# Turned squares through HBM: one transfer out and four back, in place of sixteen inside SBUF

## The chip, the cores and the metric

The kernel runs on one core of one Trainium2 chip. The metric is the device time of one execution in microseconds (us). Three runs of the kernel before took 966.94 to 967.55 us, with a median of 967.31 us.

The engines are TensorE (PE; its weight loads are shown apart as PEld), VectorE (DVE), ScalarE (ACT), GpSimd (POOL) and SyncE (SP). SP computes nothing here: it issues the DMA transfers, in program order, and waits for semaphores in between.

## The reference

Two graph layers work on 4096 nodes with 128 features and one dense 4096x4096 matrix `adj`. The first averages over neighbours, the second is a Chebyshev recurrence of five terms.

```python
A1 = alpha * adj + (1 - alpha) * I                  # layer 0
y  = relu((A1 @ x) / A1.sum(axis=1)[:, None] @ W.T + b)
x  = layernorm(x + y)
t0, t1 = x, adj @ x                                 # layer 1
for _ in range(2, 5):
    t_next = 2.0 * (adj @ t1) - t0
    t0, t1 = t1, t_next
x  = layernorm(x + sum(coeff[k] * t_k @ theta[k]))
```

So `adj`, 64 MB in float32, is needed for five products one after the other.

## The kernel before

**Tiling.** The nodes are cut into 8 blocks of 512 columns. A piece of `adj` is 256 x 512 numbers (128 partitions x 1024, 512 KB). For every piece ACT rounds the float32 numbers to a high part `a_hi` (line 455) and DVE takes the rest, `a_lo` (line 623). TensorE multiplies three times for each half of a piece: high by high, low by high, high by low (lines 918 to 920). The right-hand side, `v`, is split in the same way into `v_hi` and `v_lo`.

**Sweeps and rows.** There are five sweeps over `adj`, one for each product, and each has eight steps `g`, one for each block of 512 result columns, called rows here. `g` counts through, so that rows 8 to 31 are the middle sweeps. Their pieces are mostly used twice while they are in SBUF: once for the sweep's own product (bank `p_cur`), and two pieces later for the product of the sweep after it (bank `p_next`), as far as the `v` of that sweep is known by then. A row in the middle sweeps therefore ends with its result being turned into a new `v` block, and the next row's last `p_next` products ask for that very block.

**How a row's result becomes a new v.** The result is `vt`, with features on partitions. The product wants nodes on partitions, so each 128x128 tile has to be transposed. For 18 rows (those with `g % 8` from 1 to 6 in the middle sweeps, `by_queue`) this is done without TensorE, in these steps:

1. DVE joins the result into `vt` (line 647).
2. DVE transposes 32x32 squares in place into `squares`, one half of `nat` (line 855).
3. SP moves the squares to where they belong, into `tiles`, the other half of `nat`: `move_squares`, 16 transfers inside SBUF of 16 KB each (line 366), whose runs are 32 numbers, 128 bytes.
4. ACT makes `v_hi` of `tiles` (line 577), and DVE `v_lo` (line 720). This pair is called "land" in the order.

The rows are named by `k = 0..17` below, in their order; `k = 0` is row 9.

**What sets the order.** `plan_order` writes one list of steps by hand-set distances, and every engine walks through it. The split of a piece stands four pieces ahead of its product (`AHEAD`), in ACT's and DVE's programs alike. "land" stands nine positions behind the row's end, or directly before the first product that asks for it, whichever is earlier. SP issues one raw load for each piece, into 8 slots (`RAW_SLOTS`); before a load it waits until the slot's old piece has been split. `move_squares(g)` stands in SP's program at a fixed piece, `steps[g]["last"] + RAW_SLOTS + AHEAD + 1`; while SP waits or issues there, no raw load is issued. There is one `squares` and one `tiles` buffer: the next row's transpose waits until the move before has landed, and the next move until `v_lo` has been made of the one before.

Of the kernel before, what the change touches and what calls it, by code (L numbers as in the profile page):

```python
# [171 lines left out]
CLOSING_LAST = [(0, "deg"), (1, "w"), (1, "dev"), (1, "rstd"), (1, "norm"), (4, "turn"), (5, "first")]  # L172


def graph_layers(nc, a_pieces, a_nodes, x_nat, x_t, alpha, w_t, b, theta, out):
    pieces, steps = plan_pieces()
    order = plan_order(pieces, steps)
    made_by = {(st["s"] + 1, st["n"]): st["g"] for st in steps}
# [45 lines left out]
    with ExitStack() as ctx:  # L224
# [74 lines left out]
        v_hi_ready, v_lo_ready = sem("v_hi_ready"), sem("v_lo_ready")  # L299
        first_done = sem("first_done")  # L300
        stored = [sem(f"stored{q}") for q in range(2)]
        squares_turned, landed = sem("squares_turned"), sem("landed")
        term_hi, term_lo, term_used = sem("term_hi"), sem("term_lo"), sem("term_used")
        final_hi, final_lo = sem("final_hi"), sem("final_lo")
        theta_hi, theta_lo = sem("theta_hi"), sem("theta_lo")
# [4 lines left out]
        def col(n):  # L310
            return slice(n * BLK, (n + 1) * BLK)
# [2 lines left out]
            return slice(n * BLK + t * P, n * BLK + (t + 1) * P)  # L314


        squares, tiles = nat[:, 0, :], nat[:, 1, :]
        SQ = 32

        def t4(t):  # L320
            return slice(t * P, (t + 1) * P)
# [32 lines left out]
        @block.sync  # L354
        def _(sp):
            def move_squares(g):

                k = queue_at[g]
                sp.wait_ge(squares_turned, k + 1)
                if k == 0:  # L360
                    sp.wait_ge(turned, turned_due[NB])
                else:
                    sp.wait_ge(v_lo_ready, queue_rows[k - 1] + 1)
                for p in range(P // SQ):
                    for c in range(P // SQ):
                        sp.dma_start(  # L366
                            tiles[c * SQ:(c + 1) * SQ, :].rearrange("i (t f) -> i t f", t=MT)[:, :, p * SQ:(p + 1) * SQ],
                            squares[p * SQ:(p + 1) * SQ, :].rearrange("i (t n) -> i t n", t=MT)[:, :, c * SQ:(c + 1) * SQ],
                        ).then_inc(landed, 16)

            for i, pc in enumerate(pieces):
                for g in queue_rows:
                    if i == steps[g]["last"] + RAW_SLOTS + AHEAD + 1:
                        move_squares(g)
                if i >= RAW_SLOTS:
                    old = pieces[i - RAW_SLOTS]
                    if old["s"] == 0 and not old["by_node"]:
                        sp.wait_ge(summed, in_sum[i - RAW_SLOTS])
                    if old["direct"]:
                        sp.wait_ge(direct_used, old["at"] + 1)  # L380
                    else:
                        sp.wait_ge(hi_ready, old["at"] + 1)
                        sp.wait_ge(lo_ready, old["at"] + 1)
                if i == 0:
                    sp.dma_start(raw[:, 0, 0:BLK], a_pieces[pc["n"], pc["m"], 0, :, 0:BLK]).then_inc(raw_first, 16)
                    sp.dma_start(raw[:, 0, BLK:PW], a_pieces[pc["n"], pc["m"], 0, :, BLK:PW]).then_inc(raw_in[0], 16)
                    continue
                if pc["g"] == 0 and pc["part"] == 0:
                    sp.dma_start(yt[:, col(pc["m"])], x_nat[pc["m"]]).then_inc(x_in[pc["m"]], 16)
                sp.dma_start(raw[:, i % RAW_SLOTS, :], a_pieces[pc["n"], pc["m"], pc["part"]]).then_inc(raw_in[i % RAW_SLOTS], 16)  # L390
                if i == 4:
                    sp.dma_start(al[:, 0:1], alpha.to_broadcast([P, 1])).then_inc(al_in, 16)
                if i == 8:
                    sp.dma_start(wt[:], w_t).then_inc(w_in, 16)
                    sp.dma_start(bb[:], b.to_broadcast([P, P])).then_inc(b_in, 16)
                    sp.dma_start(th[:], theta).then_inc(th_in, 16)
                if pc["s"] == 0 and i == steps[pc["g"]]["first"] + 9:

                    sp.dma_start(vt[:, 0, col(pc["n"])], x_t[pc["n"]]).then_inc(xt_in[pc["n"]], 16)
            for q in range(2):  # L400
                t = TPH * q + 1
                sp.wait_ge(tile_dve, q + 1)
                sp.dma_start(out[steps[LAST]["n"], :, t, :], nat[:, ln_index(LAST) % 2, t4(t)]).then_inc(tile_stored, 16)
# [32 lines left out]
        def _(act):  # L436
# [88 lines left out]
            for kind, i in order:  # L525
                if kind == "cur":
                    if i + AHEAD < len(pieces):
                        split_hi(i + AHEAD)
                    if i in term_split:
                        term_high(term_split[i])  # L530
                    if i in final_split:
                        final_high(final_split[i])
                    if i == theta_split:
                        act.wait_ge(theta_ready, 1)
                        act.wait_ge(w_done, NB)
                        act.wait_ge(deg_done, NB)
                        nc.scalar.activation(th_split[:, 0, :, :], th[:, 0:K - 1, :], ACT.Copy).then_inc(theta_hi, 1)
                    if i in node_due:
                        sum_nodes(*node_due[i])
                    pc = pieces[i]  # L540
                    if pc["s"] == 0 and i == steps[pc["g"]]["last"] - 4:

                        act.wait_ge(xt_in[pc["n"]], 16)
                        if pc["g"] == 0:
                            act.wait_ge(alpha_ready, 1)
                        nc.scalar.activation(vt[:, 0, col(pc["n"])], vt[:, 0, col(pc["n"])], ACT.Copy,
                                             scale=al[:, 1:2]).then_inc(x_scaled, 1)
                    continue
                if kind == "next":
                    g = pieces[i]["g"]  # L550
                    if i == steps[g]["next_last"] and part[g] < PLAIN_PARTS:
                        copy_part(g)
                    continue
                g = i
                s, n = steps[g]["s"], steps[g]["n"]
                q = ln_index(g)
                if kind == "tail":
                    finish(g)
                elif kind == "dev":
                    deviation(q)  # L560
                elif kind == "norm" and s == 0:
                    normalise(q, nat[:, q % 2, :])
                elif kind == "norm":
                    if g >= FINAL + 2:
                        act.wait_ge(stored[q % 2], 16 * ((g - FINAL) // 2))
                    normalise(q, p_out[q % 2])
                    act.wait_ge(nat_ready, MT * (q + 1))
                    act.dma_start(out[n], nat[:, q % 2, :].rearrange("p (t f) -> p t f", t=MT)).then_inc(stored[q % 2], 16)
                elif kind == "turn" and s == 0:
                    act.wait_ge(turned, turned_due[g])  # L570
                    nc.scalar.copy(yt[:, col(n)], p_turn[:]).then_inc(vt_copied, 1)
                elif kind == "first":
                    act.wait_ge(first_done, g + 1)
                    nc.scalar.activation(v_hi[:, 1, col(n)], p_first[:], ACT.Copy).then_inc(v_hi_ready, 1)
                elif kind == "land":
                    act.wait_ge(landed, 16 * (P // SQ) ** 2 * (queue_at[g] + 1))
                    nc.scalar.activation(v_hi[:, (s + 1) % 2, col(n)], tiles, ACT.Copy).then_inc(v_hi_ready, 1)  # L577
                elif kind == "turn" and s < SWEEPS - 1 and g not in queue_at:
                    act.wait_ge(turned, turned_due[g])
                    nc.scalar.activation(v_hi[:, (s + 1) % 2, col(n)], p_turn[:], ACT.Copy).then_inc(v_hi_ready, 1)  # L580
# [5 lines left out]
        def _(dve):  # L586
# [129 lines left out]
            def split_v_lo(g):  # L716
                s, n = steps[g]["s"], steps[g]["n"]
                dve.wait_ge(v_hi_ready, g + 1)
                src = p_first[:] if s == 0 else tiles if g in queue_at else p_turn[:]
                nc.vector.tensor_tensor(v_lo[:, (s + 1) % 2, col(n)], src,  # L720
                                        v_hi[:, (s + 1) % 2, col(n)].bitcast(F32), ALU.subtract).then_inc(v_lo_ready, 1)

# [73 lines left out]
            for kind, i in order:  # L796
# [51 lines left out]
                elif kind == "turn" and g in queue_at:  # L848
                    k, s, n = queue_at[g], steps[g]["s"], steps[g]["n"]
                    dve.wait_ge(joined, g + 1)  # L850
                    if k == 0:
                        dve.wait_ge(turned, turned_due[NB])
                    else:
                        dve.wait_ge(landed, 16 * (P // SQ) ** 2 * k)
                    nc.vector.transpose(squares, vt[:, s % 2, col(n)]).then_inc(squares_turned, 1)
                elif kind in ("first", "land") or kind == "turn" and g >= NB:
                    split_v_lo(g)

# [234 lines left out]
```

## Time and profile before

| | |
|---|---|
| median of 3 runs | 967.31 us |
| profiled execution | 970.31 us |
| its span, first to last instruction | 968.1 us |
| mean granted TensorE clock | 0.996 |
| PE busy | 949.5 us, 98% |
| DVE busy | 694.7 us, 72% |
| ACT busy | 499.3 us, 52% |
| the 288 small transfers of `move_squares` | 16 KB each, 1.9 us from issue to landing (median) |

The profiled execution is one run of its own: it took 3.0 us more than the median of the runs, and 2.2 us of it lie outside the span. All positions in the trace are us from the span's start. In a timeline row the last number in brackets is the idle time of the engine before that instruction, and the instruction that ended it. A matmul's start is what to read: one starts each 0.23 us at full clock while the shown duration, 0.39 us, overlaps the next one.

### The profile page before, as it was taken

How to read it: one execution, taken by the hardware profiler on the slowest of the kernel's cores; microseconds unless marked ns; L12 is line 12 of the kernel's file. 1: busy time of each engine (PE TensorE's matmuls, PEld its weight loads, DVE VectorE, ACT ScalarE, POOL GpSimd, SP SyncE). 2: the span in 40 equal slices, each digit the busy share in tenths (PEclk: the TensorE clock that was granted, in tenths of full speed). 3: DMA queues.
4: the chain of work that ended last, by engine and by line, in shares of the span. 5: the costliest groups of instructions: out<-in, count | busy, mean ns of one | idle time of the engine just before them, and what ended most of it. 6: DMA issues, size and time to landing. Idle time of an engine off the chain costs nothing.

```text
span 968.1 us, 13116 instructions
## 1 busy us (share of the span) xinstructions
PE 949.5 (98%) x4164; PEld 756.8 (78%) x4164; DVE 694.7 (72%) x856; ACT 499.3 (52%) x620; POOL 32.6 (3%) x43
## 2 busy tenths in 40 slices
PE   7999999999999899999999999999999999999998
PEld 3466778888887688888887888888788888888887
DVE  5999989998986555555575665555766555588996
ACT  1266566656555354443454443444444443567884
POOL 0111011010110000000000000000000000000000
PEclk9999999999999899999999999999999999999999
DMA  9998989887775556764755755765476664869993
GB/s 342 407 370 313 344 311 353 288 326 242 239 231 164 167 188 227 246 224 125 288 190 166 282 200 190 282 225 180 160 277 227 244 220 128 285 215 315 403 409 112
DMA packets 112401, 244.61 MB, mean 253 GB/s; under 512 B 49232, under 2 KB 53840, under 8 KB 112336
## 3 DMA queue, kind: packets, MB, share of 16 engines
q1 hardware_dynamic: 104544, 227.39, 67.0%
q0 software_dynamic: 3520, 14.16, 4.0%
q10 hardware_dynamic: 4272, 2.23, 0.8%
q8 instruction: 37, 0.61, 0.3%
q14 instruction: 28, 0.23, 0.1%
HBM read 236.91 MB, written 2.10 MB: 247 GB/s over the span
## 4 chain that ended last, share of the span: by engine, by line
PE 90%; SPq 3%; DMA 3%; DVE 1%; ACT 1%; issue 1%; ACTq 0%; DVEq 0%
PE p_cur L918 17%; PE p_cur L920 16%; PE p_cur L919 16%; PE p_next L918 10%; PE p_next L920 10%; PE p_next L919 10%; PE p_cur L903 5%; SPq L366 3%; DMA raw<-a_pieces 2%; PE p_first L1001 1%; PE p_rows L956 1%; PE p_turn L990 1%; PE p_deg L967 1%; DMA nat<-nat 1%; PE p_cur L941 1%
## 5 line engine op out<-in xcount | busy, mean ns | idle before, releaser
L623 DVE TENSOR_TENSOR a_lo<-raw,a_hi 128x1024 fp32r<-128x1024 f32 x377 | 457.0, 1235 | 188.7 <-ACT a_hi L455 181.9
L455 ACT ACTIVATE a_hi<-raw 128x1024 fp32r<-128x1024 f32 x377 | 386.9, 1054 | 269.3 <-PE p_next L920 246.3
L918 PE MATMUL p_cur<-a_hi,v_hi 128*128 128x512 f32 x740 | 295.2, 399 | 0.4 <-issue 0.4
L920 PE MATMUL p_cur<-a_hi,v_lo 128*128 128x512 f32 x740 | 289.2, 391 | 0.0
L919 PE MATMUL p_cur<-a_lo,v_hi 128*128 128x512 f32 x740 | 288.7, 390 | 0.0
L918 PE MATMUL p_next<-a_hi,v_hi 128*128 128x512 f32 x448 | 178.8, 399 | 6.2 <-DVE v_lo L720 6.2
L920 PE MATMUL p_next<-a_hi,v_lo 128*128 128x512 f32 x448 | 175.1, 391 | 0.0
L919 PE MATMUL p_next<-a_lo,v_hi 128*128 128x512 f32 x448 | 174.9, 390 | 0.0
L918 PEld LDWEIGHTS p_cur<-a_hi,v_hi 128*128 128x128 f32 x740 | 139.3, 188 | 32.1 <-issue 3.6
L919 PEld LDWEIGHTS p_cur<-a_lo,v_hi 128*128 128x128 f32 x740 | 139.3, 188 | 31.1 <-issue 2.6
L920 PEld LDWEIGHTS p_cur<-a_hi,v_lo 128*128 128x128 f32 x740 | 139.1, 188 | 29.6
L616 DVE TENSOR_TENSOR col_sum<-col_sum,raw 128x1024 f32<-128x1024 f32 x85 | 103.7, 1220 | 3.8 <-DMA raw<-a_pieces 2.6
L918 PEld LDWEIGHTS p_next<-a_hi,v_hi 128*128 128x128 f32 x448 | 84.5, 189 | 26.0 <-ACT v_hi L577 6.5
L919 PEld LDWEIGHTS p_next<-a_lo,v_hi 128*128 128x128 f32 x448 | 84.6, 189 | 18.2 <-issue 1.2
L920 PEld LDWEIGHTS p_next<-a_hi,v_lo 128*128 128x128 f32 x448 | 84.4, 188 | 17.9
L903 PE MATMUL p_cur<-raw,yt 128*128 128x512 f32 x156 | 72.7, 607 | 6.1 <-DMA yt<-x_nat 5.0
L903 PEld LDWEIGHTS p_cur<-raw,yt 128*128 128x128 f32 x156 | 29.3, 193 | 38.1 <-issue 25.1
L500 ACT ACTIVATE nodes<-nodes 128x1024 f32<-128x1024 f32 (+3 forms) x28 | 28.6, 1022 | 31.6 <-DMA nodes<-a_nodes 31.6
L720 DVE TENSOR_TENSOR v_lo<-nat,v_hi 128x512 fp32r<-128x512 f32 x18 | 12.5, 692 | 44.2 <-ACT v_hi L577 44.2
L577 ACT ACTIVATE v_hi<-nat 128x512 fp32r<-128x512 f32 x18 | 11.4, 633 | 62.9 <-DMA nat<-nat 62.9
L428 POOL DMA_DIRECT2D nodes<-a_nodes x28 | 15.2, 544 | 189.2 <-ACT nodes L500 189.2
L647 DVE SCALAR_TENSOR_TENSOR vt<-p_cur,vt 128x512 f32<-128x512 f32 x27 | 18.5, 685 | 0.6 <-PE p_cur L920 0.6
(127 smaller groups left out, 399.4 us busy)
## 6 DMA issues: line engine op xcount, KB each, us to landing
raw<-a_pieces SPq DMA_DIRECT2D x415, 512.0 KB, 5.6
nodes<-a_nodes POOLq DMA_DIRECT2D x12, 512.0 KB, 5.7
nodes<-a_nodes POOLq DMA_DIRECT2D x8, 640.0 KB, 7.1
nat<-nat SPq DMA_DIRECT2D x288, 16.0 KB, 1.9
vt<-x_t SPq DMA_DIRECT2D x8, 256.0 KB, 6.2
yt<-x_nat SPq DMA_DIRECT2D x7, 256.0 KB, 10.7
out<-nat ACTq DMA_DIRECT2D x7, 256.0 KB, 9.3
nodes<-a_nodes POOLq DMA_DIRECT2D x4, 384.0 KB, 6.2
```

The lines of the kernel that those rows point to most:

```text
L366: sp.dma_start(tiles[c * SQ:(c + 1) * SQ, :].rearrange("i (t f) -> i t f", t=MT)[:, :, p * SQ:(p + 1) * SQ], squares[p * SQ:(p + 1) * SQ, ...
L428: pool.dma_start(nodes[:, :node_cols(g)], a_nodes[t, :, start:start + node_cols(g)]).then_inc(nodes_in, 16)
L455: nc.scalar.activation(a_hi[:, slot(i), :], raw[:, i % RAW_SLOTS, :], ACT.Copy).then_inc(hi_ready, 1)
L500: nc.scalar.activation(some, some, ACT.Copy, accum_out=node_sum[:, g % 2, t:t + 1]).then_inc(nodes_summed, 1)
L616: nc.vector.tensor_tensor(col_sum[:], col_sum[:], raw[:, i % RAW_SLOTS, :], ALU.add).then_inc(summed, 1)
L623: nc.vector.tensor_tensor(a_lo[:, slot(i), :], raw[:, i % RAW_SLOTS, :], a_hi[:, slot(i), :].bitcast(F32), ALU.subtract).then_inc(lo_ready, 1)
L647: ins = nc.vector.scalar_tensor_tensor(out=dst, in0=src, scalar=TWICE[s], in1=dst, op0=ALU.mult, op1=ALU.add)
L720: nc.vector.tensor_tensor(v_lo[:, (s + 1) % 2, col(n)], src, v_hi[:, (s + 1) % 2, col(n)].bitcast(F32), ALU.subtract).then_inc(v_lo_ready, 1)
L903: ins = nc.tensor.matmul(bank[:], yt[:, tile(m, pc["part"] * PT + t)], raw_tile(h, t), start=starts and t == 0, stop=ends and t == PT - 1)
L918: nc.tensor.matmul(bank[:], vh, hi, start=starts and t == 0, stop=False)
L919: nc.tensor.matmul(bank[:], vh, lo, start=False, stop=False)
L920: ins = nc.tensor.matmul(bank[:], vl, hi, start=False, stop=ends and t == PT - 1)
```

## The change

The move of the squares now goes by HBM. A buffer `bounce` of 128 x 512 float32 (256 KB) is added in HBM. `move_squares` issues one transfer of all squares into it, waits on SP until that has landed, and issues four transfers back, one for each 32 partitions of `tiles`. In HBM a run of 128 numbers (512 bytes) is contiguous for them. To make that so, DVE's transpose now writes the squares in another order (reading `vt` with strides of squares), and ACT and DVE read `tiles` in that order and write `v_hi` and `v_lo` with the strides that put it right. `move_squares` also stands one piece earlier in SP's program.

```diff
-                for p in range(P // SQ):
-                    for c in range(P // SQ):
-                        sp.dma_start(
-                            tiles[c * SQ:(c + 1) * SQ, :].rearrange("i (t f) -> i t f", t=MT)[:, :, p * SQ:(p + 1) * SQ],
-                            squares[p * SQ:(p + 1) * SQ, :].rearrange("i (t n) -> i t n", t=MT)[:, :, c * SQ:(c + 1) * SQ],
-                        ).then_inc(landed, 16)
+                sp.dma_start(bounce, squares).then_inc(bounced, 16)
+                sp.wait_ge(bounced, 16 * (k + 1))
+                for c in range(NSQ):
+                    sp.dma_start(
+                        tiles[c * SQ:(c + 1) * SQ, :].rearrange("n (b e) -> n b e", b=NSQ),
+                        bounce.rearrange("(b n) (c e) -> c n b e", b=NSQ, c=NSQ)[c],
+                    ).then_inc(landed, 16)
...
-                    if i == steps[g]["last"] + RAW_SLOTS + AHEAD + 1:
+                    if i == steps[g]["last"] + RAW_SLOTS + AHEAD:
                         move_squares(g)
...
-                    nc.scalar.activation(v_hi[:, (s + 1) % 2, col(n)], tiles, ACT.Copy).then_inc(v_hi_ready, 1)
+                    wait_landed(act, queue_at[g] + 1)
+                    nc.scalar.activation(by_square(v_hi[:, (s + 1) % 2, col(n)]),
+                                         tiles.rearrange("p (c t e) -> p c t e", t=MT, c=NSQ),
+                                         ACT.Copy).then_inc(v_hi_ready, 1)
...
-                    nc.vector.transpose(squares, vt[:, s % 2, col(n)]).then_inc(squares_turned, 1)
+                    nc.vector.transpose(squares.rearrange("p (c t e) -> p c t e", t=MT, c=NSQ),
+                                        by_square(vt[:, s % 2, col(n)])).then_inc(squares_turned, 1)
```

`v_lo` is changed as `v_hi` is. `by_square(ap)` is `ap.rearrange("p (t c e) -> p c t e", t=4, c=4)`, and `wait_landed` waits for four transfers for each row instead of sixteen.

On SP, around the moves of k = 0 and k = 1, the program of before reads (`nat<-nat` is the move, `raw<-a_pieces` are raw loads):

```order
L390 DMA raw<-a_pieces 128x1024 x26
L366 DMA nat<-nat 32x4x32 x16
L390 DMA raw<-a_pieces 128x1024 x4
L366 DMA nat<-nat 32x4x32 x16
L390 DMA raw<-a_pieces 128x1024 x8
```

and the changed program at the same place:

```order
L400 DMA raw<-a_pieces 128x1024 x25
L373 DMA bounce<-nat 128x512
L376 DMA nat<-bounce 32x4x128 x4
L400 DMA raw<-a_pieces 128x1024 x4
L373 DMA bounce<-nat 128x512
L376 DMA nat<-bounce 32x4x128 x4
L400 DMA raw<-a_pieces 128x1024 x8
```

One raw load that stood ahead of the first move stands behind it now, and the distance to the second is as it was.

On DVE, from the transpose of k = 0 (`nat<-vt`) to that of k = 1, the program of before reads:

```order
L855 STREAM_TRANSPOSE nat<-vt 128x512
L623 TENSOR_TENSOR a_lo<-raw,a_hi 128x1024 x3
L647 SCALAR_TENSOR_TENSOR vt<-p_cur,vt 128x512
L623 TENSOR_TENSOR a_lo<-raw,a_hi 128x1024
L720 TENSOR_TENSOR v_lo<-nat,v_hi 128x512
L855 STREAM_TRANSPOSE nat<-vt 128x512
```

and the changed program:

```order
L873 STREAM_TRANSPOSE nat<-vt 128x512
L635 TENSOR_TENSOR a_lo<-raw,a_hi 128x1024 x3
L659 SCALAR_TENSOR_TENSOR vt<-p_cur,vt 128x512
L635 TENSOR_TENSOR a_lo<-raw,a_hi 128x1024
L733 TENSOR_TENSOR v_lo<-nat,v_hi 128x4x4x32
L873 STREAM_TRANSPOSE nat<-vt 128x512
```

Nothing moves on DVE: the fourth `a_lo` stands before `v_lo` in both, and only the shape of `v_lo` differs.

## Rows read from the trace of the kernel before

**Rows 1.** The page, section 1: busy us, share of the span, instructions.

```profile
PE 949.5 (98%) x4164; PEld 756.8 (78%) x4164; DVE 694.7 (72%) x856; ACT 499.3 (52%) x620; POOL 32.6 (3%) x43
```

**Rows 2.** Windows: stretch, busy us (x instructions) by engine, granted clock, DMA share, GB/s.

```profile
318.00:360.00 42.00, 38.17 (x155) 30.92 (x156) 21.57 (x22) 16.20 (x18) 0.00 (x0) 0.92 0.54 177
360.00:480.00 120.00, 120.00 (x530) 99.19 (x529) 65.70 (x62) 54.89 (x60) 0.00 (x0) 1.00 0.64 218
480.00:520.00 40.00, 39.25 (x177) 32.01 (x176) 27.07 (x29) 19.79 (x24) 0.00 (x0) 1.00 0.53 164
```

**Rows 3.** Waits of PE over the whole span: total us, times, longest.

```profile
PE p_next L918 <- DVE v_lo L720: 6.2, 4, 3.8
```

**Rows 4.** Timeline of PE: start, duration, line, operation, idle before.

```profile
316.52 0.40 PE L920 MATMUL p_cur<-a_hi,v_lo 128*128 128x512 f32 x1
317.91 0.47 PE L918 MATMUL p_next<-a_hi,v_hi 128*128 128x512 f32 x1 [0.99 <-DVE v_lo L720]
...
329.39 0.40 PE L920 MATMUL p_cur<-a_hi,v_lo 128*128 128x512 f32 x1
333.62 0.77 PE L918 MATMUL p_next<-a_hi,v_hi 128*128 128x512 f32 x1 [3.83 <-DVE v_lo L720]
...
339.31 0.40 PE L919 MATMUL p_next<-a_lo,v_hi 128*128 128x512 f32 x1
...
517.10 0.40 PE L920 MATMUL p_cur<-a_hi,v_lo 128*128 128x512 f32 x1
518.24 0.47 PE L918 MATMUL p_next<-a_hi,v_hi 128*128 128x512 f32 x1 [0.75 <-DVE v_lo L720]
...
699.01 0.40 PE L920 MATMUL p_cur<-a_hi,v_lo 128*128 128x512 f32 x1
700.07 0.47 PE L918 MATMUL p_next<-a_hi,v_hi 128*128 128x512 f32 x1 [0.66 <-DVE v_lo L720]
```

**Rows 5.** Windows around the wait of k = 0, columns as in rows 2.

```profile
320.00:329.60 9.60, 9.60 (x43) 7.71 (x42) 4.93 (x5) 4.36 (x5) 0.00 (x0) 1.00 0.15 23
329.60:333.60 4.00, 0.19 (x1) 0.01 (x1) 1.39 (x3) 0.63 (x1) 0.00 (x0) 0.86 0.48 94
333.60:339.30 5.70, 5.68 (x13) 4.45 (x14) 1.72 (x2) 1.06 (x1) 0.00 (x0) 0.50 0.90 333
```

**Rows 6.** Chain that ended last, 318 to 334: start, us, what.

```profile
319.55 0.74 SPq L366
...
330.25 1.85 DMA nat<-nat
...
332.12 0.64 ACT v_hi L577
...
332.79 0.70 DVE v_lo L720
```

**Rows 7.** DMA issues of the page and of 860 to 968: transfer, queue, count, size, us to landing.

```profile
raw<-a_pieces SPq DMA_DIRECT2D x415, 512.0 KB, 5.6
...
nat<-nat SPq DMA_DIRECT2D x288, 16.0 KB, 1.9
...
out<-nat ACTq DMA_DIRECT2D x7, 256.0 KB, 9.3
...
yt<-x_nat ACTq DMA_DIRECT2D x1, 64.0 KB, 4.1
...
out<-nat SPq DMA_DIRECT2D x2, 64.0 KB, 1.6
```

**Rows 8.** Timeline of ACT, then of DVE, where the changed order binds.

```profile
327.80 1.06 ACT L455 ACTIVATE a_hi<-raw 128x1024 fp32r<-128x1024 f32 x1 [1.66 <-PE p_next L920]
...
328.94 1.23 DVE L623 TENSOR_TENSOR a_lo<-raw,a_hi 128x1024 fp32r<-128x1024 f32 x1 [0.90 <-ACT a_hi L455]
...
515.07 0.68 DVE L647 SCALAR_TENSOR_TENSOR vt<-p_cur,vt 128x512 f32<-128x512 f32 x1
```

More of the change, by code:

```diff
@@ L172, with graph_layers @@
 CLOSING_LAST = [(0, "deg"), (1, "w"), (1, "dev"), (1, "rstd"), (1, "norm"), (4, "turn"), (5, "first")]
-def graph_layers(nc, a_pieces, a_nodes, x_nat, x_t, alpha, w_t, b, theta, out):
+def graph_layers(nc, a_pieces, a_nodes, x_nat, x_t, alpha, w_t, b, theta, out, bounce):
     pieces, steps = plan_pieces()
@@ L301, in graph_layers @@
         stored = [sem(f"stored{q}") for q in range(2)]
-        squares_turned, landed = sem("squares_turned"), sem("landed")
+        squares_turned, bounced, landed = sem("squares_turned"), sem("bounced"), sem("landed")
         term_hi, term_lo, term_used = sem("term_hi"), sem("term_lo"), sem("term_used")
@@ L318, in graph_layers, with by_square, wait_landed @@
         SQ = 32
+        NSQ = P // SQ
+        def by_square(ap):
+            return ap.rearrange("p (t c e) -> p c t e", t=MT, c=NSQ)
+        def wait_landed(eng, k):
+            eng.wait_ge(landed, 16 * NSQ * k)
         def t4(t):
@@ L575, in _ @@
                 elif kind == "land":
-                    act.wait_ge(landed, 16 * (P // SQ) ** 2 * (queue_at[g] + 1))
-                    nc.scalar.activation(v_hi[:, (s + 1) % 2, col(n)], tiles, ACT.Copy).then_inc(v_hi_ready, 1)
+                    wait_landed(act, queue_at[g] + 1)
+                    nc.scalar.activation(by_square(v_hi[:, (s + 1) % 2, col(n)]),
+                                         tiles.rearrange("p (c t e) -> p c t e", t=MT, c=NSQ),
+                                         ACT.Copy).then_inc(v_hi_ready, 1)
                 elif kind == "turn" and s < SWEEPS - 1 and g not in queue_at:
@@ L718, in split_v_lo @@
                 dve.wait_ge(v_hi_ready, g + 1)
-                src = p_first[:] if s == 0 else tiles if g in queue_at else p_turn[:]
+                if g in queue_at:
+                    high = by_square(v_hi[:, (s + 1) % 2, col(n)])
+                    nc.vector.tensor_tensor(by_square(v_lo[:, (s + 1) % 2, col(n)]),
+                                            tiles.rearrange("p (c t e) -> p c t e", t=MT, c=NSQ),
+                                            high.bitcast(F32), ALU.subtract).then_inc(v_lo_ready, 1)
+                    return
+                src = p_first[:] if s == 0 else p_turn[:]
                 nc.vector.tensor_tensor(v_lo[:, (s + 1) % 2, col(n)], src,
@@ L853, in _ @@
                     else:
-                        dve.wait_ge(landed, 16 * (P // SQ) ** 2 * k)
-                    nc.vector.transpose(squares, vt[:, s % 2, col(n)]).then_inc(squares_turned, 1)
+                        wait_landed(dve, k)
+                    nc.vector.transpose(squares.rearrange("p (c t e) -> p c t e", t=MT, c=NSQ),
+                                        by_square(vt[:, s % 2, col(n)])).then_inc(squares_turned, 1)
                 elif kind in ("first", "land") or kind == "turn" and g >= NB:
@@ L1089 @@
     out = nc.dram_tensor("out", (NB, MT, P, P), F32, kind="ExternalOutput").ap()
-    graph_layers(nc, *args, out.rearrange("n t p f -> n p t f"))
+    bounce = nc.dram_tensor("bounce", (P, BLK), F32, kind="Internal").ap()
+    graph_layers(nc, *args, out.rearrange("n t p f -> n p t f"), bounce)
     r = run_bass_kernel_spmd(nc, [arrays], core_ids=[0])
```

## The prediction

> **What bounds the kernel now.** I read the page's busy times first, then the windows, the waits of TensorE, its timeline at those waits, and last the chain through the first of them.
>
> TensorE is busy 98% of the span, DVE 72%, ACT 52% [rows 1], so a gain must come out of the 2% in which TensorE stands, or out of stretches in which it runs slowly. The windows say where these are: from 360 to 480 it is busy 120.00 of 120 us and starts 530 matmuls, one each 0.226 us, the pace that I use for "full"; 318 to 360 lacks 3.8 us and has a mean clock of 0.92, and 480 to 520 lacks 0.75 [rows 2]. The waits name the cause: `p_next` waited for DVE's `v_lo` four times, 6.2 us in all, 3.8 us the longest [rows 3].
>
> The timeline gives the four. The wait before 317.91 belongs to row 8, which is turned on TensorE and isn't touched. The other three are rows of the moves: k = 0 at 333.62, k = 6 at 518.24, k = 12 at 700.07 [rows 4]. At the pace of 0.23 us the next matmul would have started at 329.62, 517.33 and 699.24, so the starts are 4.00, 0.91 and 0.83 us late.
>
> k = 0 costs more than its wait. During the wait the granted clock falls; from 333.6 to 339.3 it is 0.50, which is 1.2 of 2.4 GHz [rows 5]. From 333.62 to 339.31 there are 13 starts in 5.69 us [rows 4, 5]; at full pace they take 13 x 0.226 = 2.94. That is 2.75 us more.
>
> So everything that the moves cost TensorE is 4.00 + 2.75 + 0.91 + 0.83 = 8.5 us. The other 15 rows cost nothing now: TensorE doesn't wait for them.
>
> **What a move takes now.** At k = 0 the first of the 16 issues starts at 319.55, right behind the transpose, and takes 0.74; the last ends at about 330.25 and lands 1.85 later; ACT's `v_hi` starts at 332.12, DVE's `v_lo` at 332.79, the matmul at 333.62 [rows 6]. The sixteen issues are 10.7 of the 12.6 us: 0.6 each and 0.04 between, but for one that took longer. The transfers themselves hide behind each other.
>
> **What it will take.** One issue out (0.74), its landing in HBM, SP's wake-up (0.05), four issues back at 0.645 (2.58), the last one's landing.
>
> - The landing of 256 KB in HBM isn't in the trace under these conditions. From below: 64 KB from SP's queue to HBM land in 1.6 us at the quiet end of the kernel. From above: 256 KB on ACT's queue land in 9.3 us, in the last sweep between raw loads [rows 7]. At k = 0 DMA is quiet: its share is 0.15 from 320 to 329.6 [rows 5], since SP stands in the move and issues no raw load. I take 2.15, near the lower row, with 192 KB more at the 333 GB/s of [rows 5], 0.6.
> - The landing of 64 KB from HBM: from below the 1.9 of the 16 KB moves, from above the 4.1 of ACT's 64 KB load at the program's start [rows 7]. I take 2.0, near the lower row for the same reason.
>
> Sum: 0.74 + 2.15 + 0.05 + 2.58 + 2.0 = 7.5 us in place of 12.6. At k = 0 the squares land at 327.1 and not at 332.1. With both upper rows it is 0.74 + 9.3 + 0.05 + 2.58 + 4.1 = 16.8 us, which is the slow rival below.
>
> **What is late next at k = 0.** Not all of the 4.00 us goes. In DVE's program the fourth `a_lo` stands between the transpose and `v_lo`, before as after. It runs from 328.94 to 330.17, because it waits for ACT's `a_hi` (327.80 to 328.86), which waits for TensorE to release a slot at 327.7 [rows 8]; nothing of that is changed. So `v_hi` can run from 328.87 to 329.5, `v_lo` from 330.13 to 330.85, and TensorE starts 0.14 later (as at 333.62), at 330.95. It would have gone on at 329.62: 1.3 us are still lost, as idle time in the profile's way of counting about 1.1. Any landing up to 329.4 gives this same start, so my 327.1 has 2.3 us to spare, and the choice between the bounds matters only beyond that.
>
> And the clock: at 317.91 a wait of 0.99 us left it at full, while that of 3.83 brought it down [rows 4, 5]. 1.1 is close to the former, so I count the 2.75 us as gained.
>
> At k = 6 and k = 12 the same order doesn't bind. Ahead of `v_lo` at k = 6 DVE has a join that ends at 515.75 [rows 8], and TensorE needs the pair at 517.33. Five us less of move removes 0.91 and 0.83 entirely.
>
> Gain: 4.00 - 1.3 + 2.75 + 0.91 + 0.83 = 7.2 us.
>
> **The other edits.** The strided transpose, `v_hi` and `v_lo` handle the same 512 numbers for each partition, and I take them at their old durations. From below they can gain nothing that matters. From above, let each be 0.3 us slower: the transpose and `v_hi` lie in the 2.3 us to spare, `v_lo` lies on the path at k = 0 alone, 0.3 us; elsewhere DVE's 28% and ACT's 48% of free time hide 18 x 0.3 each.
>
> SP reaches the move one raw load earlier and then waits for the squares. Behind it in SP's program are the raw loads alone. At k = 0 the load that slips behind the move is that of the twelfth piece after the row, while the fourth split after the transpose, at 328.94, is that of the ninth. In the trace of before SP was held in that move from 319.55 to 330.25 [rows 6], and TensorE was full again from 360 on [rows 2]; now it is held until about 325. I price this at nothing; if the cover were gone, it would be one landing of a raw load, 5.6 us [rows 7], at a row, at most. It also takes one 512 KB load out of the queue ahead of the transfer to HBM.
>
> The extra HBM traffic is 18 x 512 KB = 9.4 MB, in stretches where the DMA share is 0.53 to 0.64 [rows 2]; it replaces 18 x 2048 small runs by 18 x 640.
>
> **The sum.** The profiled execution of 970.31 us, whose span is 968.1, would come to 963.1. The runs' median stands 3.0 us under it; I take the gain over as it is: 967.31 - 7.2 = 960.1 us.
>
> **Rivals.**
>
> 1. *The clock falls all the same, or `v` comes a little later.* At k = 0 a wait remains, and if 1.1 us is enough, 2.75 us are lost as now. For it: the clock had fallen within the 4 us window of the wait already (0.86 in its mean, [rows 5]). Against it: the 0.99 us wait. Gain 7.2 - 2.75 = 4.4, that is 962.9 us. The Trainium skill (TensorE: Matmul & The Clock Gate, "What's actually happening") says that the throttled state is the default and that activity releases it, on a window that runs free of the kernel; by that the same wait could fall differently from run to run, and the trace, with one fall in four waits, doesn't exclude it.
> 2. *The way by HBM takes as long as the sixteen issues.* If the two landings add up to 9.2 us and not 4.15, the squares land at 332.1 again, and nothing changes: 967.3. Against it: 1.6 and 1.9 in quiet stretches [rows 7].
> 3. *Slower: the write to HBM comes home late.* Two landings now follow each other where one was left before. With the upper rows, 16.8 us, `v` comes 4.2 us later than now at k = 0, 6 and 12; then the last two wait 5 us each, and the clock falls there too: 3 x 4.2 + 2 x 2.75 = 18 us, 985 us. It decides from 12.6 us on, at about 3 us for each us beyond. For it: 9.3 us is the only row of a 256 KB write to HBM. Against it: it stands between raw loads at full rate, and SP issues none during the move. The Trainium skill (DMA: Bandwidth & Descriptors, "Anatomy of one DMA") gives a fixed part of about 2.0 us for a DMA, mostly the receipt of the last write, and warns of long delays where the target is HBM; with its 2.0 us plus bytes at 436 GB/s, fitted for another issuing path, the sum would be 8.2 us and the forecast the same, so by its numbers this rival fails and by its warning it stands. The 1.6 us of 64 KB written to HBM agrees with its numbers.
>
> **How the numbers follow.** Forecast 0.70 (957.5 to 962, from a `v` that isn't held by the order at k = 0, 958.8, to `v_lo` 0.3 us slower and half a microsecond of spread between runs); rival 1 0.14; rival 2 0.07; rival 3 0.09. The range takes in forecast and rival 1 and a part of the way to no change: 957.5 to 966.0. This kernel's runs tell a difference of about 0.2%, 1.9 us, from none. Faster by more than that: 0.70 + 0.14, 0.84; within it, rival 2: 0.07; slower: 0.09.
>
> **What would show it.** The write should land about 2 us, the last read about 7.5 us after the transpose at k = 0. `p_next` should wait about 1.1 us near 330 with `a_lo` ending just ahead of `v_lo`, and not at all in k = 6 and k = 12. The granted clock should stay at 1.00 from 318 to 360. I am wrong if `v_hi` still waits for DMA while TensorE stands, if a wait for a raw load appears in the middle sweeps, or if the transpose takes much longer than 0.7 us.

## The result and the profile after

The changed kernel takes 963.98 us (median of 6 runs, 962.32 to 965.02), and the kernel before, in 6 runs, 968.6 us (966.94 to 970.58). The medians differ by 4.6 us. The ratio is 0.9947, with a 95% interval of 0.9932 to 0.9961: 5.1 us of 968.6 faster, between 3.8 and 6.6. The profiled execution took 962.32 us with a span of 960.1 us, 8.0 us less than that of before. One execution of all that follow, the traced one of e2, took 1951.72 us, twice the others, and is left out of every comparison.

The page of the changed kernel, first the busy times, then the two kinds of transfer that are new (size, median us from issue to landing):

```profile
PE 946.1 (99%) x4164; PEld 755.3 (79%) x4164; DVE 693.0 (72%) x856; ACT 499.5 (52%) x620; POOL 33.8 (4%) x43
...
bounce<-nat SPq DMA_DIRECT2D x18, 256.0 KB, 2.0
nat<-bounce SPq DMA_DIRECT2D x72, 64.0 KB, 2.0
```

TensorE is busy 3.4 us less than in [rows 1], with the same matmuls. The stretch at half clock that is gone is 2.75 us of it; the rest means nothing, since traces without such a stretch differ by 1.5 us among themselves (946.1 us here, 947.6 in e4 below). Both new landings take 2.0 us, counted from the start of the issue. The waits of TensorE over the whole span answer [rows 3]:

```profile
PE p_next L937 <- DVE v_lo L733: 1.1, 1, 1.1
...
PE p_next L937 <- DVE v_lo L738: 1.0, 1, 1.0
```

Line 738 is row 8, which the change doesn't touch. Of the three waits of the moves one is left, of 1.1 us. The windows answer [rows 2] (busy us by engine, granted clock, DMA share, GB/s):

```profile
318.00:360.00 42.00, 40.87 (x180) 33.48 (x179) 24.91 (x26) 20.19 (x24) 0.00 (x0) 1.00 0.65 225
360.00:480.00 120.00, 120.00 (x530) 99.21 (x530) 64.57 (x61) 54.51 (x58) 0.00 (x0) 1.00 0.66 224
480.00:520.00 40.00, 40.00 (x181) 32.94 (x180) 29.11 (x32) 21.53 (x26) 0.00 (x0) 1.00 0.63 220
...
620.00:720.00 100.00, 100.00 (x445) 82.55 (x444) 64.79 (x67) 48.12 (x52) 0.00 (x0) 1.00 0.65 227
```

From 318 to 360 TensorE starts 180 matmuls in place of 155, at full clock throughout. From 360 to 830 TensorE is busy throughout. What is left near 330 is seen in three timelines of the changed kernel, of TensorE, SP and DVE (start, duration, line, operation, idle before), which answer to [rows 4, 6, 8]:

```profile
328.68 0.40 PE L939 MATMUL p_cur<-a_hi,v_lo 128*128 128x512 f32 x1
330.21 0.47 PE L937 MATMUL p_next<-a_hi,v_hi 128*128 128x512 f32 x1 [1.13 <-DVE v_lo L733]
```

```profile
318.83 0.33 SPq L373 DMA_DIRECT2D bounce<-nat  x1
320.89 1.75 SPq L376 DMA_DIRECT2D nat<-bounce  x4
322.75 2.82 SPq L400 DMA_DIRECT2D raw<-a_pieces  x4
```

```profile
318.10 0.71 DVE L873 STREAM_TRANSPOSE nat<-vt 128x512 f32<-128x512 f32 x1
...
326.65 0.68 DVE L659 SCALAR_TENSOR_TENSOR vt<-p_cur,vt 128x512 f32<-128x512 f32 x1
328.23 1.23 DVE L635 TENSOR_TENSOR a_lo<-raw,a_hi 128x1024 fp32r<-128x1024 f32 x1 [0.90 <-ACT a_hi L465]
329.38 0.68 DVE L733 TENSOR_TENSOR v_lo<-nat,v_hi 128x512 fp32r<-128x512 f32 x1
```

The transpose ends at 318.81. The issue of the squares starts at 318.83, and SP goes on when they are in HBM, at 320.89. The four issues back end at 322.64. The last of them starts at 322.2 and lands 2.1 us later, at 324.3: 5.5 us behind the transpose (12.6 before). `v_lo` starts right behind `a_lo` at 329.38, without waiting for a transfer. TensorE loses 328.91 to 330.21, 1.30 us. SP is free for raw loads 3.9 us behind the transpose.

### The profile page after: what moved, and what is told of

Read it like the earlier page. It is cut to its first block, busy times and chain, and to the rows that moved or that the text cites. A ratio compares the mean times of both kernels' runs of the same rounds, so it can differ in the third digit from the quotient of the medians.

```text
span 960.1 us, 12918 instructions
## 1 busy us (share of the span) xinstructions
PE 946.1 (99%) x4164; PEld 755.3 (79%) x4164; DVE 693.0 (72%) x856; ACT 499.5 (52%) x620; POOL 33.8 (4%) x43
## 4 chain that ended last, share of the span: by engine, by line
PE 95%; DMA 2%; DVE 1%; ACT 1%; SPq 0%; issue 0%; ACTq 0%; DVEq 0%
PE p_cur L937 17%; PE p_cur L939 17%; PE p_cur L938 17%; PE p_next L937 11%; PE p_next L939 11%; PE p_next L938 11%; PE p_cur L922 5%; DMA raw<-a_pieces 2%; PE p_first L1020 1%; PE p_rows L975 1%; PE p_turn L1009 1%; PE p_deg L986 1%; PE p_cur L960 1%; PE p_cur L959 1%; PE p_cur L961 1%; ACT a_hi L465 0%
## 5 line engine op out<-in xcount | busy, mean ns | idle before, releaser
L442 POOL TENSOR_TENSOR half_sum<-col_sum 128x512 f32<-128x512 f32 x8 | 17.8, 2230 | 63.4 <-DVE col_sum L628 63.4
L473 ACT ACTIVATE std<-mv,eps 128x4 f32<-128x4 f32 x15 | 4.5, 298 | 27.2 <-DVE mv L681 27.2
```

The costliest lines, as they stand in the source:

```text
L442: nc.gpsimd.tensor_tensor(half_sum[:], col_sum[:, 0:BLK], col_sum[:, BLK:PW], ALU.add).then_inc(halved, 1)
```

## The experiments

All were timed against the kernel before on the same chip, in two groups of four, with 17 runs of before in each (medians 968.61 and 968.9 us).

**e0: the kernel before, once more.** No edit.

> The kernel before, unchanged, so that each run's span and granted clock are listed. Theory (the price is the wait of k = 0 plus the clock's fall behind it): ratio 1.000, and where runs differ by some 2 to 3 us, the mean clock differs with them (0.996 where the fall costs 2.75 us, nearer 1.000 where it costs less). Rival (runs differ for something else, as the first sweep's loads): clocks alike in all runs while times differ.

Measured: 968.98 us, ratio 0.9998 (0.9986 to 1.001). The runs do differ with their clock. Of these 12 runs and the 34 of before beside them, by mean granted clock:

| clock | runs | median us | lowest and highest |
|---|---|---|---|
| 0.999 | 9 | 967.48 | 966.46, 968.90 |
| 0.998 | 13 | 968.43 | 967.72, 970.75 |
| 0.997 | 17 | 969.21 | 967.69, 971.87 |
| 0.996 | 6 | 970.62 | 969.26, 972.06 |
| 0.995 | 1 | 971.19 | |

About 3 us lie between 0.999 and 0.996 (correlation -0.70). The profiled execution on which the forecast rested, 970.31 us at 0.996, belongs to the long end of this spread. That of e0, 969.38 us at 0.997, shows the same place (windows, then TensorE's timeline):

```profile
330.80:334.00 3.20, 0.27 (x2) 0.07 (x1) 1.49 (x3) 0.63 (x1) 0.00 (x0) 0.98 0.53 114
334.00:337.10 3.10, 3.10 (x8) 2.43 (x9) 0.43 (x1) 0.14 (x1) 0.00 (x0) 0.50 1.00 407
337.10:345.00 7.90, 7.90 (x36) 6.53 (x35) 4.68 (x5) 4.88 (x6) 0.00 (x0) 0.99 0.35 94
```

```profile
330.63 0.40 PE L920 MATMUL p_cur<-a_hi,v_lo 128*128 128x512 f32 x1
333.96 0.77 PE L918 MATMUL p_next<-a_hi,v_hi 128*128 128x512 f32 x1 [2.93 <-DVE v_lo L720]
...
337.41 0.39 PE L920 MATMUL p_cur<-a_hi,v_lo 128*128 128x512 f32 x1
```

The wait costs 3.1 us (330.86 to 333.96) and not 4.0. The difference is one issue: in the execution of before the ninth of the sixteen took 1.52 us, and in e0 none took more than 0.74. Half clock lasts until 337.1: 8 starts in 3.45 us that take 1.81 at full pace, 1.6 us and not 2.75. k = 6 and 12 cost 0.90 and 0.66 here.

The rival has its part too. In eight traces, those of before, of the changed kernel and of e0, e1, e3, e4, e5 and e6, the first product that asks for the `v` of row 8 starts between 317.2 and 319.4 us. No move stands ahead of it, so these 2.2 us of spread are not of the moves.

**e1: the changed kernel, with the move at its old place on SP.**

```diff
-                    if i == steps[g]["last"] + RAW_SLOTS + AHEAD:
+                    if i == steps[g]["last"] + RAW_SLOTS + AHEAD + 1:
```

> The changed kernel with the move at its old place on SP, one raw load later. Theory (only the time from the transpose to the landing counts, and there are over 3 us to spare at k = 0): the same time as the changed kernel within 1 us, ratio to before 0.995, wait of p_next near 330 about 1.1 us. Rival (standing ahead of one raw load is what makes the way by HBM quick): the write lands behind a 512 KB load, 1.3 us or more later at some rows, and the gain shrinks by 1 to 3 us.

Measured: 963.22 us, ratio 0.9938 (0.9923 to 0.9952), the wait near 330 is 1.1 us. The place on SP gives none of the gain. At k = 1 the write does land later, as the rival had it, 3.9 us after its issue and not 2.0, but there is time to spare for it.

**e2: the kernel before, with the move one raw load earlier.** The converse edit in `before`.

> The kernel before with one edit alone: the sixteen moves stand one raw load earlier on SP. Theory (the sixteen issues are the time, and the place on SP is worth nothing): same as before within 1 us, ratio 1.000, p_next waits about 3 to 4 us at k = 0. Rival (a raw load less ahead of the moves frees the way): the wait at k = 0 shrinks by over 1 us and the time by 1 to 2 us, ratio 0.998.

Measured: 969.8 us, ratio 1.0004 (0.9991 to 1.0016), the same. No trace shows the wait at k = 0 of this kernel; the time alone speaks against the rival.

**e4 and e5: the squares go to HBM two and four times.** With N = 2 and N = 4:

```diff
-                sp.dma_start(bounce, squares).then_inc(bounced, 16)
-                sp.wait_ge(bounced, 16 * (k + 1))
+                for again in range(N):
+                    sp.dma_start(bounce, squares).then_inc(bounced, 16)
+                    sp.wait_ge(bounced, 16 * (N * k + again + 1))
```

> The changed kernel with the transfer to HBM made twice, one after the other, so that the squares land some 2 us later (about 7.9 us behind the transpose). Theory (only waits of p_next count, and 3.5 us are spare at k = 0): the same waits as the changed kernel and its time within 1 us, ratio to before 0.994 to 0.995. Rival (what made the fourfold transfer 16 us slower than before is a price for each transfer that SP waits for): a third of its 21 us above the changed kernel, 7 us, ratio 1.002.

Measured with N = 2: 963.86 us, ratio 0.9943 (0.9929 to 0.9957), the same waits as the changed kernel:

```profile
PE p_next L938 <- DVE v_lo L734: 1.1, 1, 1.1
PE p_next L938 <- DVE v_lo L739: 1.0, 1, 1.0
```

At k = 0 the squares land 7.5 us behind the transpose. So 2 us more on the way cost nothing, as spare time at k = 0 has it.

> The changed kernel, but the transfer to HBM is made four times, one after the other (same data, SP waits for each), before the four come back. The landing at k = 0 is then about 12.0 us behind the transpose, as before the change (12.6). Theory (only the time to the landing counts): the waits of before come back, 3 to 3.5 us near 330 with the clock at 0.50 behind it, 0.7 each in k = 6 and 12, and the time is that of before within 1.5 us, ratio 0.999. Rival (the gain is in fewer and longer DMA runs, or in SP's early place): the time stays well under before, ratio under 0.996, although the landing is as late.

Measured with N = 4: 984.69 us, ratio 1.0154 (1.0135 to 1.0174), 16 us slower than before. Neither the theory nor the rival had that. At k = 0 the theory holds: the squares land 11.5 us behind the transpose, and the wait is back, 2.78 us, with half clock behind it. But the next move, k = 1, meets something new. The chain of e5 from 331 to 353 (start, us, what):

```profile
334.60 7.17 DMA bounce<-nat
...
341.78 2.04 DMA bounce<-nat
...
343.84 2.02 DMA bounce<-nat
...
345.88 2.03 DMA bounce<-nat
```

SP had issued four raw loads of 512 KB from 331.11 to 332.9, 1.7 us ahead of this move, and the first write landed 7.2 us after its issue; each further one took 2.0. The squares of k = 1 came home at 351.3, 16.8 us behind their transpose. Over the 18 rows it is 11.5 to 19.1 us, where 12.0 was expected (waits from 318 to 830: total us, times, longest):

```profile
ACT v_hi L588 <- DMA nat<-bounce: 122.2, 17, 12.1
...
ACT a_hi L466 <- DMA raw<-a_pieces: 10.2, 17, 2.1
```

In the kernel before, ACT waited 62.9 us for the moves in this stretch, and never for a raw load. What TensorE loses by it can be added up. From its first product with the `v` of row 8 to its last matmul it takes 21.6 us more than in the changed kernel. It stands at seven places: four times for `v_lo`, and three times for the split of a piece, which stands behind `v_hi` in ACT's program and behind `v_lo` in DVE's. The longest of the three, ACT first, then DVE and TensorE:

```profile
561.32 0.63 ACT L588 ACTIVATE v_hi<-nat 128x512 fp32r<-128x512 f32 x1 [11.54 <-DMA nat<-bounce]
...
562.99 1.23 DVE L636 TENSOR_TENSOR a_lo<-raw,a_hi 128x1024 fp32r<-128x1024 f32 x1 [0.31 <-ACT a_hi L466]
...
564.32 0.77 PE L938 MATMUL p_cur<-a_hi,v_hi 128*128 128x512 f32 x1 [3.24 <-issue]
```

The seven starts are 14.6 us late in all, against 1.3 at k = 0 in the changed kernel, and four stretches at half clock, 17.1 us long together, cost half of that: 13.3 + 8.5 = 21.8 us. So late squares are the whole price, as the theory had it; what it had wrong is how late they come. SP, held in the move, issues the raw loads late, and the next write follows close behind them. At k = 1 the write landed 7.2 us after its issue where it followed the last raw load by 1.7 us (here), 3.9 us at 3.6 (e1), 3.7 us at 4.1 (e4) and 2.0 us at 5.1 (the changed kernel). I read this from the traces; a kernel that changes this distance alone was not tried.

**e6: sixteen moves inside SBUF, eight on SP and eight on POOL.** The moves of before, nothing through HBM.

```diff
+        def move_squares(eng, g, halves, done):
...
+            for p in halves:
...
+                    move_squares(sp, g, (0, 1), landed)
...
+            for g in queue_rows:
+                move_squares(pool, g, (2, 3), landed2)
```

> The kernel before with the sixteen moves inside SBUF kept, eight issued on SP and eight on POOL at the same time; nothing goes by HBM. Eight issues and a landing are about 7.1 us in place of 12.6. Theory (only the time to the landing counts): p_next waits about 1.1 us at k = 0 and not at k = 6 and 12, and the time is that of the changed kernel within 1.5 us, ratio 0.994 to 0.996. Rival (longer runs or the way by HBM are worth something by themselves): it stays nearer to before, ratio over 0.997.

Measured: 964.07 us, ratio 0.9946 (0.9931 to 0.996), that of the changed kernel. Its transfers, and TensorE at k = 0:

```profile
nat<-nat SPq DMA_DIRECT2D x144, 16.0 KB, 2.3
nat<-nat POOLq DMA_DIRECT2D x144, 16.0 KB, 2.1
```

```profile
330.20 0.40 PE L923 MATMUL p_cur<-a_hi,v_lo 128*128 128x512 f32 x1
331.73 0.47 PE L921 MATMUL p_next<-a_hi,v_hi 128*128 128x512 f32 x1 [1.13 <-DVE v_lo L722]
```

The wait at k = 0 is the same 1.13 us; the squares land 6.5 us behind the transpose. At k = 12 they land 11.6 us behind it (12.0 before), and TensorE starts 0.46 us late (0.92 before), where no wait was expected:

```profile
694.16 0.47 PE L921 MATMUL p_next<-a_hi,v_hi 128*128 128x512 f32 x1 [0.29 <-DVE v_lo L722]
```

The way by HBM and the longer runs are worth nothing by themselves in this kernel; a shorter way from transpose to landing is.

**e3: the changed kernel, "land" one position earlier.**

```diff
-                stages = [(1, "turn"), (9, "land")]
+                stages = [(1, "turn"), (8, "land")]
```

> The changed kernel with the land step one position earlier in the order (8 and not 9 behind the row's end), so that at k = 0 v_lo stands ahead of the fourth a_lo. Theory (the 1.3 us left at k = 0 are DVE's order, not the transfer): p_next no longer waits near 330, v_lo ends at about 328.0, and the time is 1.3 us under that of the changed kernel, ratio to before 0.9935. Rival (what is left is the transfer's): p_next still waits about 1.1 us, same time as the changed kernel.

Measured: 961.31 us, ratio 0.9918 (0.9904 to 0.9932). The wait near 330 is gone. DVE's timeline:

```profile
327.49 0.68 DVE L659 SCALAR_TENSOR_TENSOR vt<-p_cur,vt 128x512 f32<-128x512 f32 x1
328.09 0.68 DVE L733 TENSOR_TENSOR v_lo<-nat,v_hi 128x512 fp32r<-128x512 f32 x1
328.69 0.70 DVE L873 STREAM_TRANSPOSE nat<-vt 128x512 f32<-128x512 f32 x1
329.32 1.18 DVE L635 TENSOR_TENSOR a_lo<-raw,a_hi 128x1024 fp32r<-128x1024 f32 x1
```

`v_lo` ends ahead of the fourth `a_lo`, and TensorE goes on at its pace. What was left at k = 0 was the order. By the ratios it gains 2.8 us on the changed kernel, with intervals of 1.4 us on either side, so the times can't tell 1.3 from 2.8. The traces can: from the first product with the `v` of row 8 to the last matmul the changed kernel takes 638.4 us (317.20 to 955.60) and e3 637.0 (318.03 to 955.05). That is 1.4 us, 1.3 of it at k = 0.

**e8: e3, and the splits of theta and of the x terms one piece later.**

```diff
-    term_split = {steps[g]["first"] - 5: g for g in term_rows}
-    theta_split = steps[NB + 1]["last"]
+    term_split = {steps[g]["first"] - 4: g for g in term_rows}
+    theta_split = steps[NB + 1]["last"] + 1
```

> The changed kernel with the land step one position earlier (as the run before with 8 in place of 9) and with the splits of theta and of the x terms one piece later, so that they no longer stand ahead of v_lo of row 8. Theory (the two splits, 0.69 us each, are what keeps v_lo of row 8 back): the wait of 1.0 us near 317 goes too, and the time is 1 us under that of the kernel with the land step alone, ratio 0.991. Rival (row 8 waits for its transpose on TensorE): the wait stays at 1.0 and the time too.

Measured: 960.84 us, ratio 0.9915 (0.99 to 0.9931), the fastest. The wait of row 8 is gone from the waits; the start is still 0.28 us later than the pace (318.55) has it:

```profile
318.32 0.40 PE L939 MATMUL p_cur<-a_hi,v_lo 128*128 128x512 f32 x1
318.83 0.47 PE L937 MATMUL p_next<-a_hi,v_hi 128*128 128x512 f32 x1
```

In its time this can't be told from e3: 0.5 us, where 1 was expected and the intervals are wider. Its trace shows half of the expected gain: the product of row 8 comes 0.88 us earlier than in e3, and two starts near 497.4 and 499.6 are late by 0.4 us together, which they are not in e3.

## Why the prediction was right, and where its size was off

- **What bounds, and where the gain lies.** Right. The moves cost TensorE time at k = 0, 6 and 12 alone; all three changed as said, and the clock stayed at 1.00 from 318 to 360.
- **The way by HBM.** 7.5 us forecast, 5.5 measured at k = 0. The sum counted two issues twice. The 330.25 of [rows 6] is where the sixteenth issue starts, not where it ends: SP's timeline of before has all sixteen from 319.55 to 330.85, and the 10.7 us are fifteen of them.

```profile
319.55 11.30 SPq L366 DMA_DIRECT2D nat<-nat  x16
```

So the rows' times to landing are counted from the start of the issue and hold it already. Without the 0.74 and one 0.645 the same sum gives 6.1 us. The landings were about right (2.15 and 2.0 forecast, 2.06 with SP's wake-up and 2.1 measured). The rest is the issues back, taken at 0.645 from the small moves, which took 0.43. None of this cost anything, since the order decides. For the write, the Trainium skill (DMA: Bandwidth & Descriptors, "Anatomy of one DMA") gives about 2.0 us plus the bytes at 436 GB/s, for transfers that GpSimd issues; by that 256 KB would take an estimated 2.6 us. The trace has 2.0 in all, on SP's queue, and the measurement decides. The prediction says that the 1.6 us of 64 KB written to HBM agrees with these numbers; it lies under them, for by them it would be an estimated 2.2 us. Its sum by them is 8.1 us, not 8.2, which changes nothing.
- **What is late next at k = 0.** Right: 1.3 us forecast, 1.30 measured, with `a_lo` just ahead of `v_lo`. e3 shows that it is the order.
- **The other edits at nothing.** Right: transpose 711 ns as before, `v_hi` 615 and `v_lo` 686 ns (633 and 692 before); e1 and e2 put the place on SP at nothing.
- **Rival 1**, the clock falls all the same: not seen; six runs of the changed kernel have 0.999 or 1.0, and a fall as long as that of e0, 1.6 us lost, would bring the mean to about 0.998. **Rival 2** failed. **Rival 3**, a write that comes home late, isn't what the changed kernel does, but e5 shows that its mechanism exists: 7.2 us behind four raw loads and 16.8 us to the landing. That its sum of upper rows is 16.8 as well is chance: in e5 four writes are in it.
- **The sum.** 7.2 us were forecast, 5.1 (3.8 to 6.6) measured; the time is 963.98 where 960.1 was forecast, inside the range. The step that was off is "I take the gain over as it is". The price of k = 0, 4.00 + 2.75, was that of one execution at 0.996, 3.0 us over the median that I then subtracted it from. An execution that is slow for the very thing that the change removes can't give a price for the median run. The same working on e0 gives (3.1 - 1.3) + 1.6 + 0.90 + 0.66 = 5.0 us. The traces bear out both sums. The first product with the `v` of row 8 and the last matmul, in the execution of before (the former stands in [rows 4]), in e0 and in the changed kernel:

```profile
963.58 0.27 PE L1034 MATMUL p_next<-ident,vt 128*128 128x128 f32 x1
...
319.15 0.47 PE L918 MATMUL p_next<-a_hi,v_hi 128*128 128x512 f32 x1 [0.99 <-DVE v_lo L720]
...
962.65 0.27 PE L1034 MATMUL p_next<-ident,vt 128*128 128x128 f32 x1
...
317.20 0.47 PE L937 MATMUL p_next<-a_hi,v_hi 128*128 128x512 f32 x1 [0.99 <-DVE v_lo L738]
...
955.60 0.27 PE L1053 MATMUL p_next<-ident,vt 128*128 128x128 f32 x1
```

From the one to the other it is 645.7, 643.5 and 638.4 us. So the change takes 7.3 us from the execution of before and 5.1 from that of e0: the terms were right for the execution from which they were read, and the price was not that of the median run. On 968.6 us the 5.0 give 963.6. Of the 3.9 us of the miss 2.2 are this price, 1.3 the median of three runs, 967.31, which lay below the 968.6 of six, and 0.4 are left, less than the 2.2 us by which the part ahead of row 8 varies. That 963.98 lies inside the range is in part luck: the range was drawn for rival 1, which did not come, and for a part of the way to no change, and not for a price that changes from run to run.

## What to carry to other kernels

When one engine is busy 98% of the time, look for the few places where it stands, follow each to what is late, and ask what in program order stands next behind it: the order took 1.3 us of this gain. A price that is read from one profiled execution has to be set against the spread of the runs, above all where the same cause makes that spread. Traces of one program can also be laid over each other matmul by matmul: here this told 1.3 us from 2.8, and 7.3 from 5.1, where the runs' times could not. A shorter chain pays only as far as the next thing lets it; here 7.1 us less from transpose to landing bought 5, and two queues bought the same as the way by HBM.

## What the runs showed of the hardware that was not expected

- The issue of a transfer on SP took 0.33 us for 128 rows of 2 KB and 0.43 for 32 x 4 runs of 512 bytes, where the moves of 32 x 4 runs of 128 bytes took 0.60 (medians of 18, 72 and 288).
- The clock's fall isn't tied to the wait's end. Before, it was down ahead of the first matmul [rows 4, 5]; in e5, whose wait is 2.78 us, it stayed at 1.00 through the wait and fell 0.8 us into the work behind it (windows, then TensorE's timeline):

```profile
331.00:334.10 3.10, 0.32 (x3) 0.03 (x1) 1.54 (x3) 0.63 (x1) 0.00 (x0) 1.00 0.82 265
334.10:338.00 3.90, 3.90 (x11) 3.09 (x12) 0.97 (x2) 1.06 (x1) 0.00 (x0) 0.61 0.92 314
```

```profile
334.64 0.40 PE L940 MATMUL p_next<-a_hi,v_lo 128*128 128x512 f32 x1
334.88 0.53 PE L938 MATMUL p_next<-a_hi,v_hi 128*128 128x512 f32 x1
335.20 0.63 PE L939 MATMUL p_next<-a_lo,v_hi 128*128 128x512 f32 x1
```

That agrees with the Trainium skill (TensorE: Matmul & The Clock Gate, "What's actually happening"), by which the window runs free of the kernel. It may also be why waits of 3 to 4 us are followed by slow stretches of different length, 13 starts in the one execution of before and 8 in that of e0; that was not tried by itself. Shorter waits can bring a fall too: in e5 the clock fell to 0.50 just behind one of 1.9 us, which ended at 754.48, and stayed at 1.00 behind one of 1.7 us, which ended at 377.88.
